# A two-layer graph network on one core: counts loaded to all partitions, and quads without a matmul of zeros

**Profiler page.** How to read it: one execution, slowest core, us unless ns; L and a number is a source line. 1 busy time by engine, 2 the same in 40 slices (tenths; PEclk the granted TensorE clock), 3 DMA queues, 4 the chain that set the end, 5 groups by cost and what they waited for, 6 DMA issues and landing times.

```text
span 3975.7 us, 32871 instructions
## 1 busy us (share of the span) xinstructions
PE 2508.0 (63%) x10947; PEld 1898.8 (48%) x10948; DVE 1899.3 (48%) x2168; ACT 372.2 (9%) x397; POOL 2991.5 (75%) x3139
## 2 busy tenths in 40 slices
PE   4766766667666676667756556565655656555566
PEld 3554544455445455445554444444444444444444
DVE  6545555454554555545444344444434344443444
ACT  1010100101001010010100101010010100101010
POOL 7777777777777777777777777777777777777775
PEclk7777777777787777877777777777777777778777
DMA  4232232322323223232222222222222222222221
GB/s 133 78 94 75 79 94 78 91 76 78 93 78 94 75 78 94 78 92 63 82 66 63 63 63 63 65 63 62 62 63 64 63 63 62 65 62 63 62 65 53
DMA packets 151574, 293.70 MB, mean 74 GB/s; under 512 B 61619, under 2 KB 82503, under 8 KB 147958
## 3 DMA queue, kind: packets, MB, share of 16 engines
q0 software_dynamic: 100032, 205.07, 19.7%
q1 hardware_dynamic: 46630, 87.29, 6.9%
q10 hardware_dynamic: 4867, 0.79, 0.1%
HBM read 264.68 MB, written 28.25 MB: 74 GB/s over the span
## 4 chain that ended last, share of the span: by engine, by line
POOL 72%; issue 25%; PE 3%; POOLq 0%; DVE 0%; DMA 0%; ACT 0%; DVEq 0%
POOL rows L1396 71%; PE ps_agg L1807 1%; PE ps_out L1883 1%; PE ps_agg L1802 0%; PE ps_bc L1825 0%; DMA rows<-in_x_dram,idx_s 0%; POOLq L1432 0%; PE ps_agg L1883 0%; PE ps_out L1878 0%; DVE ring L2182 0%; DMA rows<-table,idx_s 0%; POOLq L1339 0%; POOLq L1426 0%; POOL mean L1392 0%; PE ps_out L1891 0%
## 5 line engine op out<-in xcount | busy, mean ns | idle before, releaser
L1396 POOL DMA_INDIRECT rows<-table,idx_s x1563 | 1486.4, 951 | 482.0 <-issue 482.0
L1396 POOL DMA_INDIRECT rows<-in_x_dram,idx_s x1507 | 1444.6, 959 | 459.5 <-issue 459.5
L1807 PE MATMUL ps_agg<-S,rows 128*128 128x130 f32 (+3 forms) x6256 | 1630.2, 413 | 0.0
L1807 PEld LDWEIGHTS ps_agg<-S,rows 128*128 128x128 f32 x6256 | 1351.9, 260 | 163.5 <-issue 72.6
L1802 PE MATMUL ps_agg<-zero_b 128*128 128x429 bf16 (+1 forms) x782 | 341.4, 437 | 1374.7 <-issue 935.6
L2182 DVE TENSOR_TENSOR ring<-ps_agg,ring 128x429 f32 (+1 forms) x782 | 457.5, 585 | 1314.0 <-PE ps_agg L1807 683.8
L1802 PEld LDWEIGHTS ps_agg<-zero_b 128*128 128x128 bf16 x782 | 90.7, 116 | 1607.5 <-issue 1277.3
L2169 DVE TENSOR_TENSOR S<-ps_iota,comb_b 128x1600 f32<-128x1600 f32 x392 | 707.7, 1818 | 107.5 <-issue 106.3
L2226 DVE TENSOR_TENSOR mean<-ps_bc,ring 128x896 f32<-128x896 f32 (+2 forms) x284 | 300.9, 1061 | 567.5 <-PE ps_bc L1825 562.3
L1883 PE MATMUL ps_out<-mean,wall 128*128 128x448 f32 (+1 forms) x1120 | 505.6, 578 | 0.0
L1812 PE MATMUL ps_agg<-hit,hit_typ 128*128 128x13 bf16 (+3 forms) x1564 | 303.7, 194 | 0.0
(11 more groups left out here) (157 smaller groups left out, 684.8 us busy)
## 6 DMA issues: line engine op xcount, KB each, us to landing
attr<-in_edge_attr_dram SPq DMA_DIRECT2D x27, 1176.0 KB, 8.4
rows<-table,idx_s POOLq DMA_INDIRECT x1563, 2.5
rows<-in_x_dram,idx_s POOLq DMA_INDIRECT x1507, 2.5
x_in<-in_x_dram SPq DMA_DIRECT2D x54, 224.0 KB, 2.7
table<-h_s SPq DMA_DIRECT2D x54, 224.0 KB, 2.3
table<-outT SPq DMA_DIRECT2D x27, 224.0 KB
xt_s<-table SPq DMA_DIRECT2D x27, 224.0 KB, 3.7
out_dram<-h_s SPq DMA_DIRECT2D x27, 224.0 KB
```

The lines of the kernel that those rows point to most:

```text
L1396: pool.indirect_dma_start(out=rows[:, o, j, :], out_offset=None, in_=(x, table)[l][:, :], in_offset=bass.IndirectOffsetOnAxis(ap=at, axis= ...
L1807: ins = t_.matmul(sums[:, :, lo:lo + w], lhsT=rows[:, o, jj, :], rhs=S[:, PLACE[o], jj, :].rearrange("p (r n) -> p r n", n=WN)[:, :, 0:w], ...
```

**Old kernel.**

- time, median of 3 runs: 3979.06 us (3978.35 to 3979.23)
- profiled execution, its time and its span: 3977.39 us, 3975.7 us
- busy: GpSimd (POOL), TensorE (PE), VectorE (DVE), ScalarE (ACT): 2991.5, 2508.0, 1899.3, 372.2 us
- chain of waits that ended last: GpSimd 72%, issue 25%, TensorE 3%
- gathers of layer 2: 1563, median 947 ns
- all DMA traffic: 293.70 MB, 74 GB/s over the span

**Task.**

```python
def _rgcn_layer(x, src, dst, edge_type, w_rel, root, bias):
    N = x.shape[0]
    seg = dst * NUM_REL + edge_type
    sums = segment_sum(x[src], seg, num_segments=N * NUM_REL)
    cnt = segment_sum(ones(seg.shape), seg, num_segments=N * NUM_REL)
    mean = (sums / maximum(cnt, 1.0)[:, None]).reshape(N, NUM_REL, -1)
    return einsum('nrd,rdo->no', mean, w_rel) + x @ root + bias
edge_type = argmax(msg[:, 16:-16], axis=1)
h = relu(_rgcn_layer(x, src, dst, edge_type, w_rel1, root1, b1))
out = layernorm(x + _rgcn_layer(h, src, dst, edge_type, w_rel2, root2, b2))
```

**Modification.** It has two parts. The reciprocals of the counts are no longer split and spread by TensorE, apart from the last half of layer 1: they are saved to DRAM as f32, and five loads per half bring them back into `mean`, each to all 128 partitions with two types (458,752 bytes, 2.3 MB per half); VectorE multiplies `mean` by `ring` in place. The multiplications, the weight matmuls and SyncE's loads and stores move to other places of the half. In the second part, the first tile of a quad gets a one-hot matrix of its own over all 39 nodes, `S_first`, whose other columns stay zero, so that its matmul starts the bank and the matmul of zeros falls away; `hit_first` does the same for the counts.

```diff
-        S = sb("S", [P, 4, GT, TCOL])
...
+        S = sb("S", [P, 4, 2, 3, TCOL])
+
+        S_first = sb("S_first", [P, 4, 2, R, QWIN])
...
+        hit_first = sb("hit_first", [P, 2, HQ, QWIN], BF16)
...
                 def save_counts(b, made):
                     sp.wait_ge(cnt_ready, made)
                     hold(b)
-                    sp.dma_start(rc_d[:, bass.ds(b * (HN // 2), nodes_of(b) // 2)],
-                                 rc_b[:, 0:nodes_of(b)].bitcast(F32)).then_inc(cnt_saved, 16)
+                    n = nodes_of(b)
+                    sp.dma_start(rc_d[bass.ds(b * (R * HN), R * HN)].rearrange("(r n) -> r n", n=HN)[:, 0:n],
+                                 rc_f[1][:, 0:n]).then_inc(cnt_saved, 16)
+
+                def load_counts(b, used):
+
+                    n = nodes_of(b)
+                    for k in range(5):
+                        if used is not None:
+                            sp.wait_ge(types_done[k] if k < 4 else out_ready, used)
+                            hold(b)
+                        sp.dma_start(mean[:, 2 * k:2 * k + 2, 0:n],
+                                     rc_d[bass.ds(b * (R * HN) + 2 * k * HN, 2 * HN)]
+                                     .rearrange("(a r n) -> a r n", a=1, n=HN)[:, :, 0:n].to_broadcast([P, 2, n])
+                                     ).then_inc(rc_in[k], 16)
...
+                    if not is_(b, 0):
+                        save_counts(b - 1, before)
+                        if not last:
+                            sp.wait_ge(cnt_saved, before * 16 if isinstance(b, int) else sp.snap(before * 16))
+                            load_counts(b - 1, None if is_(b, 1) else prev)
...
-                    sp.wait_ge(bc_ready[4], past)
-                    hold(b)
-                    sp.dma_start(rc_b[:, 0:n].bitcast(F32), rc_d[:, bass.ds(b * (HN // 2), n // 2)]
-                                 ).then_inc(cnt_in, 16)
...
                 def aggregate(l, b, par, o, h):
 
                     bank = ps_agg[(par + o) % 2][:, h, :]
-                    used = (R + 1 - l) * QWIN
-                    t_.matmul(bank[:, 0:used], lhsT=zero_b[:, 0:P], rhs=zero_b[:, 0:used], start=True, stop=False)
                     sums = bank[:, 0:R * QWIN].rearrange("p (r n) -> p r n", n=QWIN)
                     for j in range(4):
                         jj = 4 * h + j
                         lo, w = START[j], WIDE[j]
-                        ins = t_.matmul(sums[:, :, lo:lo + w], lhsT=rows[:, o, jj, :],
-                                        rhs=S[:, PLACE[o], jj, :].rearrange("p (r n) -> p r n", n=WN)[:, :, 0:w],
-                                        start=False, stop=(j == 3 and l == 1))
+                        if j == 0:
+                            ins = t_.matmul(sums, lhsT=rows[:, o, jj, :], rhs=S_first[:, PLACE[o], h, :, :],
+                                            start=True, stop=False)
+                        else:
+                            ins = t_.matmul(sums[:, :, lo:lo + w], lhsT=rows[:, o, jj, :],
+                                            rhs=S[:, PLACE[o], h, j - 1, :].rearrange("p (r n) -> p r n", n=WN)[:, :, 0:w],
+                                            start=False, stop=(j == 3 and l == 1))
                         if l == 0:
                             t = o * GT + jj
+                            if j == 0:
+                                lo, w, ones = 0, QWIN, hit_first[:, par, t // 4, :]
+                            else:
+                                ones = hit[:, par, t, 0:w]
                             ins = t_.matmul(bank[:, R * QWIN + lo:R * QWIN + lo + w],
-                                            lhsT=hit_typ[:, par, t * R:t * R + P], rhs=hit[:, par, t, 0:w],
+                                            lhsT=hit_typ[:, par, t * R:t * R + P], rhs=ones,
                                             start=False, stop=(j == 3))
                     if h == quads_of(b, o) - 1:
                         ins.then_inc(agg_ready[o], 1)
...
-                SPREADS = {(1, 0): 0, (2, 0): 1, (2, 1): 2, (3, 1): 3, (4, 0): 4}
-                TYPES = {(2, 1): (-1, 0, 1), (3, 0): (2, 3), (3, 1): (4, 5), (4, 1): (6, 7), (5, 0): (8, 9)}
+                TYPES = ({(3, 1): (-1, 0, 1), (4, 0): (2, 3), (4, 1): (4, 5), (5, 0): (6, 7), (5, 1): (8, 9)},
+                         {(2, 0): (-1, 0, 1), (3, 0): (2, 3), (3, 1): (4, 5), (4, 0): (6, 7), (5, 0): (8, 9)})
...
                 def make_S(par, o, used):
                     if used is not None:
                         dve.wait_ge(used[0], used[1])
-                    v_.tensor_tensor(S[:, PLACE[o], :, :], bc1(ps_iota[:, 0:TCOL], GT, TCOL),
-                                     bc(comb_b[:, par, o * GT:(o + 1) * GT], GT, TCOL), ALU.is_equal
+                    of = comb_b[:, par, o * GT:(o + 1) * GT].rearrange("p (h j u) -> p h j u", h=2, u=1)
+                    cols = ps_iota[:, 0:TCOL]
+                    v_.tensor_tensor(S_first[:, PLACE[o], :, :, 0:WIDE[0]],
+                                     cols.rearrange("p (a r n) -> p a r n", a=1, n=WN)[:, :, :, 0:WIDE[0]]
+                                     .to_broadcast([P, 2, R, WIDE[0]]),
+                                     of[:, :, 0:1, :].to_broadcast([P, 2, R, WIDE[0]]), ALU.is_equal)
+                    v_.tensor_tensor(S[:, PLACE[o], :, :, :],
+                                     cols.rearrange("p (a b c) -> p a b c", a=1, b=1).to_broadcast([P, 2, 3, TCOL]),
+                                     of[:, :, 1:4, :].to_broadcast([P, 2, 3, TCOL]), ALU.is_equal
                                      ).then_inc(S_ready[o], 1)
...
-                def reciprocals(par, lo, n, made, last_made, saved):
-
-                    f0, f1 = (f[:, 0:n] for f in rc_f)
+                def reciprocals(par, lo, n, made, last_made, saved, split=None):
+
+                    f0, f1 = (f[:, lo:lo + n] for f in rc_f)
                     if last_made is not None:
                         dve.wait_ge(cnt_ready, last_made)
                         dve.wait_ge(cnt_saved, saved)
                     v_.tensor_scalar(f0, ring[0:R, R, par * HN + lo:par * HN + lo + n], 1.0, None, ALU.max
                                      ).then_inc(rc_step[0], 1)
                     dve.wait_ge(rc_step[0], made)
-                    v_.reciprocal(f1, f0).then_inc(rc_step[1], 1)
+                    ins = v_.reciprocal(f1, f0)
+                    if split is None:
+                        ins.then_inc(cnt_ready, 1)
+                        return
+                    made = split
+                    ins.then_inc(rc_step[1], 1)
                     dve.wait_ge(rc_step[1], made)
                     v_.tensor_copy(rc_b[0:R, lo:lo + n], f1).then_inc(rc_step[2], 1)
...
-                def scale(b, par, lo, n, k, prev, made, bank=None):
+                def scale(b, par, lo, n, k, landed):
+
+                    dve.wait_ge(rc_in[k], landed)
+                    hold(b)
+                    here = mean[:, 2 * k:2 * k + 2, lo:lo + n]
+                    v_.tensor_tensor(here, here, ring[:, 2 * k:2 * k + 2, par * HN + lo:par * HN + lo + n], ALU.mult
+                                     ).then_inc(scaled[k], 1)
+
+                def scale_spread(par, lo, n, k, prev, made, bank=None):
+
                     dve.wait_ge(bc_ready[k], made)
                     if k == 0 and prev is not None:
 
                         dve.wait_ge(out_ready, prev)
-                    hold(b)
                     counts = ps_bc[:, :, 0:n] if bank is None else bank[:, 0:2 * n].rearrange("p (c n) -> p c n", n=n)
                     v_.tensor_tensor(mean[:, 2 * k:2 * k + 2, lo:lo + n], counts,
                                      ring[:, 2 * k:2 * k + 2, par * HN + lo:par * HN + lo + n], ALU.mult
                                      ).then_inc(scaled[k], 1)
...
-                MEANS = {1: 0, 2: 1, 4: 4}, {2: 2, 3: 3}
-                END_MEANS = {1: 0, 2: 2, 3: 4}, {1: 1, 2: 3}
...
+                MEANS = ({3: (2,), 4: (4,)}, {2: (0, 1), 3: (3,)}), ({}, {0: (0,), 1: (1, 2), 2: (3,), 3: (4,)})
+                END_MEANS = {1: (0,), 2: (2,), 3: (4,)}, {1: (1,), 2: (3,)}
+                last_rc = (2 * HALVES - 2) * 16
```

More of the change, by code:

```diff
@@ L1184, in gnn_kernel @@
         cnt_saved = sem("cnt_saved")
-        cnt_in = sem("cnt_in")
+        rc_in = [sem(f"rc_in{k}") for k in range(5)]
+        types_done = [sem(f"types_done{k}") for k in range(4)]
         bc_ready = [sem(f"bc_ready{k}") for k in range(5)]
@@ L1252, in gnn_kernel @@
         rel_t = sb("rel_t", [P, TPAD])
-        comb_all = sb("comb_all", [P, TPAD])
+        comb_all = rel_t
         pos_i = sb("pos_i", [1, QUADS], I32)
@@ L1305, in gnn_kernel @@
         sq_end = spare[0:LATE // 2, 1280:1280 + 2 * C].rearrange("p (c d) -> p c d", c=2)
-        rc_f = [z[0:R, :, :].rearrange("p c d -> p (c d)") for z in (z_s, z_end)]
+        rc_f = [z[0:R, :, :].rearrange("p c d -> p (c d)") for z in (z_end, z_s)]
```

(132 more changed lines are left out.)

39 lines of the change are left out of this document (20 added, 19 removed).

**Forecast.** GpSimd's back-to-back gathers were taken to bound the kernel. 125 us for the multiplications, less some 17 for pairs, 8 for subtractions and perhaps 2 at layer ends, gave +98 us, or 4075 us, range 4015 to 4135.

**After the run.** The edit cost 1.2% of the run time.

The changed kernel takes 4026.77 us (median of 6 runs, 4018.95 to 4029.16) beside 3979.01 us of the kernel before (6 runs, 3977.11 to 3983.19): ratio 1.0117, 95% interval 1.0104 to 1.013, so 1.2% slower, or 48 us. The forecast was 4075 us.

A forecast was written before the change was run, and what follows sets the result against it.

The forecast's parts named there:

- What bounds it: Nearly throughout: GpSimd's back-to-back gathers, 951 ns each in layer 2, set the pace; VectorE and TensorE savings are worth next to nothing.
- The main cause: In 265 of 270 multiplications: two SBUF operands instead of one in PSUM make gathers wait, 125 us at 0.47 us each.
- Loads that cost nothing: The 2.3 MB of loads per half: other queues, rows several groups ahead, so nothing counted.
- The cost of one multiplication: Each 1.09 us multiplication at a random point of a 1.25 us period: L squared over 2.5, 0.47 us.
- the pairs that run back to back: One pair of multiplications per half: the next gather falls mostly behind the second, taking off some 17 us.
- The row from which the forecast was taken: Kernel before, the 0.69 us normalisation with two SBUF operands: a gather took 1.46 us instead of 0.95.
- the way in which the cost could vanish: Multiplications at fixed phase, mostly starting just after a gather's sensitive point: only savings remain, 3968 us; chance of faster 0.07.
- What is given back: Layer 1's splitting of reciprocals: two subtractions of 0.61 us at 0.15 us give 8 us; layer ends perhaps 2.

**Why the direction was right and the size twice too large.**

**What bounds it: right.** The forecast said that GpSimd, which issues the gathers back to back, sets the pace, and that only a longer gather moves the time. VectorE worked 105 us less after the change, and the kernel got 48 us slower; the gathers of both layers took 43.7 us more, and the span grew by 43.4 us.

**The main cause: right, and shown.** The new multiplications read two operands in SBUF, where the old ones read the counts from PSUM, and a gather that begins while such an instruction runs is held until it is over and ends 0.82 us behind it. In the changed kernel 126 gathers were held so, 67.7 us in all. With one operand put back into PSUM (which leaves the sums out of the result), and the loads, the place and size of the multiplications and the quads as in the changed kernel, it took 3953.74 us where the kernel before took 3971.02 on the same chip. With two SBUF operands put into the multiplications of the kernel before (which leaves the counts out), and nothing else changed, it took 4076.25 us. The Trainium skill, in "SBUF — State Buffer", section "SBUF: two separate sides", says that VectorE and GpSimd share one pair of SBUF ports, taken as a lock for a whole instruction, also by a VectorE instruction with two SBUF inputs, against a GpSimd instruction that reads SBUF. The trace agrees that the wait lasts to the end of the instruction: held gathers, which take their indices from `idx_s` in SBUF, ended 0.81 to 0.82 us behind it. The Trainium skill says there, too, that whichever of the two starts first gets the ports for its whole instruction; for a gather that starts first the trace shows it for a moment only, since a multiplication that began within 0.03 us of one took up to 1.15 us, and one that began 0.05 us behind took its 1.08 us.

**Loads that cost nothing: right.** With one operand in PSUM, so that the multiplications held no gather, 120 MB of additional traffic left the gathers of layer 2 at a mean of 947 ns (951 before).

**The cost of one multiplication: the step that failed.** The forecast put 0.47 us on each, as an instruction of length L at a random point of a period of 1.25 us would cost L squared over 2.5, and 108 us on all 265, after 17 us taken off for the pairs that run back to back. They cost 67.7 us, 0.26 us each. The 17 us don't show apart: the 106 multiplications that run in pairs cost 0.26 us each, the other 159 cost 0.25. Two things were missed.

First, the whole length was taken, though a held gather, which takes 0.94 us undisturbed, ends only 0.82 us behind the instruction, so that about 0.13 us of the wait cost nothing. So 0.96 us of the 1.09 counts, and the cost at a random point is 0.96 squared over 2.5 = 0.37 us, 98 us for 265. The row from which the forecast was taken would have shown it: the gather of 1.46 us at 2649.67 ended at 2651.13, the normalisation at 2650.31.

Second, the phase isn't random. By that rule a multiplication should hold a gather in 0.96/1.25 = 77% of cases; in the changed kernel 126 of 265 did (48%), and in the kernel before with SBUF operands 217 of 270 (80%, 111.3 us against the rule's 100). In layer 1 of the changed kernel the third multiplication of a half holds a gather in all 26 halves, 0.48 us on average. The next gather then begins a fixed time after that multiplication's end, and VectorE's next instructions follow at a fixed distance too, so that the fourth begins about 0.05 us after a gather has begun, and the fifth 0.2 us after: these cost 0.03 and 0.01 us on average over 26 halves. That is 18 of the 30 us between the rule's 98 and the 67.7; why the other places stay below it as well was not traced. Layer 1 paid 26 us, layer 2, whose multiplications stand at other places of the half, 41 us. The forecast named this as the way in which the cost could vanish; it happened for two places of ten.

**What is given back: too small.** The forecast had 10 us: 8 for the subtractions in the splitting of reciprocals, and 2 for the ends of the layers. The traces of the two kernels show more. The delay of gathers that the new multiplications didn't hold fell from 31 to 15 us. Before, 11 us of it lay in gathers that began under the steps of the splitting: 9 under the two subtractions, 2 under the casts to bf16, which the forecast left out. Where the other 5 went was not traced. The work from the beginning of the last gather to the end fell from 26 us (3949.9 of 3975.7) to 22 us (3996.7 of 4019.1). With 2 us more between gathers, 67.7 less 16, less 3, plus 2 is about 50 us, beside 48 between the measured times. The two spans differ by 43.4 us only, because gathers that nothing held took 945.9 ns on average in the trace before and 943.6 in the one after, 7 us over 3126. That this comes from the change isn't shown: in the trace of the kernel before with the quad part alone they took 943.8.

With one operand in PSUM, the same work gained 17 us (3953.74 beside 3971.02), though the quad part alone gained nothing (3976.48).

**What to carry to other kernels.**

Where GpSimd's gathers set the pace, a VectorE multiplication, addition or subtraction with two SBUF operands is paid on GpSimd, even if VectorE itself idles half the time: keep one operand in PSUM, or count each such instruction before the change. To size it, read one held gather for where its wait ends, take off the part that runs anyway, and then ask whether the phase repeats from step to step. An average over random phases gives the order of size, and a loop whose engines follow each other can miss it by a third.

**What the runs showed that was not expected.**

Only the beginning of a gather counts: one that began 0.05 us before a multiplication of 1.08 us took 0.94 us, one that began in it took up to 0.97 us longer. Between the two VectorE waits instead: of the 17 gathers of the changed kernel that began from 30 ns before to 27 ns behind a multiplication's beginning, 16 took their 0.94 us, and the multiplication took up to 1.15 us. With one operand in PSUM no multiplication took over 1.09.

```profile
3255.55 1.13 DVE L2276 TENSOR_TENSOR mean<-mean,ring 128x896 f32<-128x896 f32 x1
3255.56 0.94 POOL L1404 DMA_INDIRECT rows<-table,idx_s  x1 [0.30 <-issue]
```

A pair of multiplications that run back to back lets a gather through between them: with each multiplication split in two of 0.62 us, a gather that began under the first of two ended 0.82 us behind that one and not behind the second. Without the holds the change is worth 0.4% (0.9957, interval 0.994 to 0.9974), by a run whose multiplications left the sums out; a way to multiply the loaded counts by the sums without two SBUF operands wasn't tried.

Two operands in SBUF are not the only case. In the trace of the kernel before, the casts of the splitting read one operand in SBUF and write bf16 there, and all 12 gathers that began in one of them, over 0.13 us before its end, were held. This one ended at 386.77, 0.83 us behind the cast:

```profile
385.56 0.38 DVE L2214 CAST rc_m<-z_s 10x448 bf16<-10x448 f32 x1
385.64 1.13 POOL L1396 DMA_INDIRECT rows<-in_x_dram,idx_s  x1 [0.30 <-issue]
```

The reciprocals, which also read one operand in SBUF and last 2.9 us, held none of the 56 gathers that began under them in the trace after. What tells the two apart was not tested.
